# Mixture gather: token numbers spread through memory, tokens split in the front, comparisons on two engines, four banks

**Profiler page.** One profiled execution on the slowest core, in us unless ns is written; L12 is line 12 of the kernel. 1 busy time (PEld: TensorE's weight loads), 2 busy tenths in 40 slices (PEclk: granted clock), 3 DMA queues, 4 the chain that ended last, 5 costly groups with the idle time before them and its releaser, 6 DMA issues. The chain is left out here.

```text
span 1324.1 us, 37503 instructions
## 1 busy us (share of the span) xinstructions
PE 1224.1 (92%) x12902; PEld 982.0 (74%) x12906; DVE 903.8 (68%) x2936; ACT 791.5 (60%) x2217; POOL 789.8 (60%) x900
## 2 busy tenths in 40 slices
PE   5999999997989998999999999999999996988996
PEld 3666666665857887788787788887887875866886
DVE  3788788785674466777778777777777773465455
ACT  3889989896554321666667666666666662545320
POOL 4666655654463204878888888888888972154310
PEclk9999999998989998899999999999999998999998
DMA  8000000000002220000000000000000000001202
GB/s 151 21 0 0 0 1 0 0 1 1 1 25 80 86 85 2 2 2 2 0 0 0 0 0 0 0 0 0 0 0 0 0 1 1 1 25 56 84 28 67
DMA packets 31217, 24.05 MB, mean 18 GB/s; under 512 B 3323, under 2 KB 29724, under 8 KB 31132
## 3 DMA queue, kind: packets, MB, share of 16 engines
q1 hardware_dynamic: 28796, 21.39, 6.0%
q10 hardware_dynamic: 2336, 1.57, 0.7%
HBM read 20.47 MB, written 2.49 MB: 17 GB/s over the span
## 5 line engine op out<-in xcount | busy, mean ns | idle before, releaser
L1707 ACT ACTIVATE f_eo_all<-b_S,b_shift 128x256 f32<-128x256 f32 x512 | 237.3, 482 | 197.4 <-DVE b_shift L1771 197.4
L1508 POOL TENSOR_TENSOR f_eo_all<-f_eo_all,b_r_sum 128x512 f32<-128x512 f32 x256 | 261.0, 1041 | 96.7 <-DVE b_r_sum L1778 96.3
L1771 DVE TENSOR_REDUCE b_shift<-b_S 128x2 f32<-128x512 f32 x256 | 158.8, 682 | 52.0 <-PE b_S L1599 52.0
L236 POOL TENSOR_TENSOR a_prob<-a_prob,a_shift 128x256 f32<-128x256 f32 (+1 forms) x128 | 103.3, 828 | 114.3 <-DVE a_shift L522 114.3
L1608 PE MATMUL b_K<-identity,f_eo_all 128*128 128x128 f32 x1024 | 134.4, 277 | 7.3 <-ACT b_v L1694 3.7
L318 PE MATMUL a_K<-identity,a_prob 128*128 128x128 f32 x768 | 120.7, 282 | 8.4 <-DVE a_o L534 7.9
L1608 PEld LDWEIGHTS b_K<-identity,f_eo_all 128*128 128x128 f32 x1024 | 111.1, 140 | 22.6 <-issue 13.0
L1623 PE MATMUL b_K<-f_eo_all,b_v 128*64 128x256 f32 x1024 | 124.6, 385 | 1.8 <-DVE f_eo_all L1783 1.8
L1707 ACT ACTIVATION_READ_ACCUMULATOR f_eo_all<-b_S,b_shift 128x1 f32 x512 | 108.7, 212 | 0.0
L522 DVE CUSTOM_DVE_ANT_0 a_prob<-a_S,a_bias 128x256 f32<-128x256 f32 x256 | 107.5, 420 | 0.0
L1623 PEld LDWEIGHTS b_K<-f_eo_all,b_v 128*64 128x64 f32 x1024 | 68.2, 136 | 50.2 <-issue 20.6
(11 more groups left out here) (239 smaller groups left out, 3242.7 us busy)
## 6 DMA issues: line engine op xcount, KB each, us to landing
f_w_w_in<-wg SPq DMA_DIRECT2D x32, 128.0 KB, 2.3
f_w_w_in<-wu SPq DMA_DIRECT2D x32, 128.0 KB, 2.3
f_w_w_down<-wd SPq DMA_DIRECT2D x32, 128.0 KB, 2.2
out<-tokens SPq DMA_DIRECT2D x1, 2048.0 KB, 8.7
a_bias<-a_bias_by_distance SPq DMA_DIRECT2D x16, 64.0 KB, 4.1
a_bias<-a_bias_by_distance ACTq DMA_DIRECT2D x16, 64.0 KB, 7.1
b_w_in<-b_wqk SPq DMA_DIRECT2D x1, 768.0 KB, 5.2
b_w_in<-b_wv SPq DMA_DIRECT2D x1, 512.0 KB, 6.0
```

The lines of the kernel that those rows point to most:

```text
L236: last = nc.gpsimd.tensor_tensor(two, two, shift[:, GH * (g % 2):GH * (g % 2) + 2, t:t + 1].broadcast_to([128, 2, cols.stop - cols.start]) ...
L1508: nc.gpsimd.tensor_tensor(prob[at][:, :, :], prob[at][:, :, :], r, ALU.mult).then_inc(s["scaled"], 1)
L1707: last = nc.scalar.activation(prob[at][:, t, :], S[i][:, N * t:N * t + N], ACT.Exp, bias=shift[:, at, t:t + 1], accum_out=total[:, at, t:t ...
L1771: nc.vector.tensor_reduce(shift[:, at, :], S[i][:, :].rearrange("p (t k) -> p t k", t=NH), AX.X, ALU.max, negate=True).then_inc(s["mx"], 1)
```

**Starting point.**

- median of 3 runs: 1326.86 us
- the profiled execution's own time: 1325.88 us
- its span: 1324.1 us
- PE busy: 1224.1 us (92%)
- DVE busy: 903.8 us (68%)
- ACT busy: 791.5 us (60%)
- POOL busy: 789.8 us (60%)
- first gather stage: 374.27 to 403.07 us

**Reference program.**

```python
scores = softmax(einsum('bsd,ed->bse', x, gate_w)).transpose(0, 2, 1)
topk_w, topk_idx = top_k(scores, 32)                      # 16 batches x 16 experts x 32 tokens
x_tok = take_along_axis(x[:, None], topk_idx[..., None], axis=2)
g = einsum('becd,efd->becf', x_tok, Wg)
u = einsum('becd,efd->becf', x_tok, Wu)
eo = einsum('becf,edf->becd', gelu(g) * u, Wd) * topk_w[..., None]
out = zeros.at[topk_idx].add(eo) + shared(x)              # shared: one dense feed-forward for all tokens
```

**Change tried.** The token numbers chosen are cast to BF16 by GpSimd, stored to a buffer in memory, and read back spread over all 128 partitions, in eight transfers of two batches each; the masked copy, the ones of each batch and the matmul that spread them go. The space into which they are read is that of the normalised tokens. The splitting of the tokens into high and low moves from the gather into the shared stage, on GpSimd, between its additions. In the gather, GpSimd makes one of the two comparisons in 10 of the 16 batches, VectorE the other 22 comparisons; there are three sets of one-hot matrices in place of two and four banks of each result in place of two. The split of the first two experts' weights is done between batches. The gathered tokens lie by batch, and the experts stage reads 16 pieces of 32 columns.

```diff
-        sp.dma_start(self.owns[:, :], self.owner).then_inc(s["o_loaded"], 16)
-        sp.dma_start(self.lies[:, :], self.batch).then_inc(s["o_loaded"], 16)
...
-        pool.wait_ge(self.s["o_loaded"], 32)
-        self.nc.gpsimd.tensor_copy(self.of_batch[:, :, :], self.lies[:, :].rearrange("p (b a) -> p b a", a=1).broadcast_to(
-            [128, self.batch.shape[1], 128])).then_inc(self.s["spread"], 1)
...
+class TokenLists:
+
+
+    BATCHES = 2
+
+    def __init__(self, nc, tag, ctx, room, E, CAP, BG, NG):
+        self.nc, self.BG, self.NG, self.slots = nc, BG, NG, E * CAP
+        self.own = ctx.enter_context(nc.sbuf_tensor(tag + "own", [128, NG, CAP], BF16))
+        self.all = room[:, :, :].rearrange("p t d -> p (t d)").bitcast(BF16).rearrange("p (b n) -> p b n", b=NB)
+        self.rows = nc.dram_tensor(tag + "rows", (NG, 128, CAP), BF16)
+        names = ["named", "stored0", "stored1"] + [f"spread{n}" for n in range(NB // self.BATCHES)]
+        self.s = ctx.enter_context(semaphores(nc, tag, " ".join(names)))
+
+    def name(self, pool, token, g):
+        self.nc.gpsimd.tensor_copy(self.own[:, g, :], token[:, g, :]).then_inc(self.s["named"], 1)
+
+    def spread(self, sp):
+        for g in range(self.NG):
+            sp.wait_ge(self.s["named"], g + 1)
+            sp.dma_start(self.rows.ap()[g, :, :], self.own[:, g, :]).then_inc(self.s[f"stored{g}"], 16)
+        for g in range(self.NG):
+            sp.wait_ge(self.s[f"stored{g}"], 16)
+            for b in range(self.BG * g, self.BG * (g + 1), self.BATCHES):
+                row = bass.AP(tensor=self.rows, offset=b * self.slots, ap=[[0, 128], [1, self.BATCHES * self.slots]])
+                sp.dma_start(self.all[:, b:b + self.BATCHES, :].rearrange("p b n -> p (b n)"), row).then_inc(
+                    self.s[f"spread{b // self.BATCHES}"], 16)
+
+    def await_batch(self, eng, b):
+        eng.wait_ge(self.s[f"spread{b // self.BATCHES}"], 16)
...
-        of_expert = sb("of_expert", [128, NG, E, CAP], BF16)
+        lists = TokenLists(nc, tag + "l_", ctx, front.xn_all, E, CAP, BG, NG)
+        xg = sb("xg", [128, NB, 2, E * CAP], F32R)
+        flat = lambda first, last: xg[:, first:last, :, :].rearrange("p b k n -> p (b k n)")
+        xt_hi, xt_lo = (flat(at, at + NB // 4).rearrange("p (b n) -> p b n", b=NB) for at in (0, NB // 4))
+        xs = flat(NB // 2, NB).rearrange("p (b k t d) -> p b k t d", b=NB, k=2, t=NH)
...
+    @blk.sync
+    def _(sp):
+        lists.spread(sp)
...
+        def split(p):
+            tiles = of_pair(p)
+            if p >= NORMS and p % 2 == 0:
+                pool.wait_ge(s["xna"], (p - NORMS) // 2 + 1)
+            if p >= NORMS and p % 2 == 1:
+                pool.wait_ge(s["xnp"], (p - NORMS) // 2 + 1)
+            two = slice(TWO * p, TWO * p + TWO)
+            of_two = xn_all[:, tiles, :].rearrange("p (b t) d -> p b t d", t=NH)
+            nc.gpsimd.tensor_copy(xs[:, two, 0, :, :], of_two).then_inc(s["xsh"], 1)
+            pool.wait_ge(s["xsh"], p + 1)
+            nc.gpsimd.tensor_tensor(xs[:, two, 1, :, :], of_two, xs[:, two, 0, :, :].bitcast(F32), ALU.subtract).then_inc(s["xsl"], 1)
+
+        added = halved = 0
         for p in range(NORMS, PAIRS, 2):
             deviations(p)
             deviations(p + 1)
@@ -802,13 +842,20 @@
             if p >= 4:
                 add(added)
                 added += 1
+        if normed:
+            for p in range(5):
+                split(p)
+            halved = 5
         for p in range(added, PAIRS - 1):
             add(p)
+            for n in range(halved, min(halved + 2, PAIRS)):
+                split(n)
+            halved = min(halved + 2, PAIRS)
+        for p in range(halved, PAIRS):
+            split(p)
         for g in range(NG):
             pool.wait_ge(s["placed"], g + 1)
-            nc.gpsimd.tensor_tensor(of_expert[:, g, :, :],
-                                    token[:, g, :].rearrange("p (a c) -> p a c", a=1).broadcast_to([128, E, CAP]),
-                                    owns[:, :].rearrange("p (e a) -> p e a", a=1).broadcast_to([128, E, CAP]), ALU.mult)
+            lists.name(pool, token, g)
         add(PAIRS - 1)
...
-def gather(nc, tag, ctx, xn_all, of_expert, of_batch, place, xg_hi, xg_lo, weights, E, CAP, BG):
-
+def gather(nc, tag, ctx, xs, lists, place, xg, weights, E, CAP):
+
+    SETS, BANKS = 3, 4
     sb = lambda name, shape, dt=F32: ctx.enter_context(nc.sbuf_tensor(tag + name, shape, dt))
     bank = lambda name: ctx.enter_context(nc.psum_tensor(tag + name, [128, 512], F32))
-    xs_hi = [sb(f"xs_hi{u}", [128, NH, D], F32R) for u in range(2)]
-    xs_lo = [sb(f"xs_lo{u}", [128, NH, D], F32R) for u in range(2)]
-    hot = [[sb(f"hot{u}{half}", [128, E * CAP], F32R) for half in range(NH)] for u in range(2)]
-    XH, XL, TK = ([bank(n + str(u)) for u in range(2)] for n in ("XH", "XL", "TK"))
-    s = ctx.enter_context(semaphores(nc, tag, "hi lo listed hot got outh outl"))
+    hot = [[sb(f"hot{u}{half}", [128, E * CAP], F32R) for half in range(NH)] for u in range(SETS)]
+    XH, XL = ([bank(n + str(u)) for u in range(BANKS)] for n in ("XH", "XL"))
+    s = ctx.enter_context(semaphores(nc, tag, "hot0 hot1 got outh outl"))
     blk = ctx.enter_context(nc.Block())
+    of_pool = lambda b: b % 3 != 0
 
     @blk.sync
     def _(sp):
@@ -1098,58 +1145,55 @@
             weights.load_gates(sp, e, e)
             weights.load_down(sp, e, e)
 
+    def compare(eng, engine, b, half):
+        need(eng, s["got"], b - SETS + 1)
+        return engine.tensor_scalar(hot[b % SETS][half][:, :], lists.all[:, b, :], place[:, half:half + 1], None, ALU.is_equal)
+
     @blk.gpsimd
     def _(pool):
         for b in range(NB):
-            need(pool, s["got"], b - 1)
-            nc.gpsimd.tensor_copy(xs_hi[b % 2][:, :, :], xn_all[:, 2 * b:2 * b + NH, :]).then_inc(s["hi"], 1)
-            pool.wait_ge(s["hi"], b + 1)
-            nc.gpsimd.tensor_tensor(xs_lo[b % 2][:, :, :], xn_all[:, 2 * b:2 * b + NH, :],
-                                    xs_hi[b % 2][:, :, :].bitcast(F32), ALU.subtract).then_inc(s["lo"], 1)
-        for e in range(weights.EARLY):
-            weights.split_low(pool, e, e)
+            if of_pool(b):
+                lists.await_batch(pool, b)
+                compare(pool, nc.gpsimd, b, 1).then_inc(s["hot1"], 1)
+            if b in (6, 11):
+                e = b // 6 - (b == 6)
+                weights.split_low(pool, e, e)
 
     @blk.scalar
     def _(act):
-        for e in range(weights.EARLY):
-            weights.split_high(act, e, 0)
         for b in range(NB):
             act.wait_ge(s["got"], b + 1)
-            nc.scalar.copy(xg_hi[:, :, b, :], XH[b % 2][:, :].rearrange("p (e c) -> p e c", c=CAP)).then_inc(s["outh"], 1)
-            nc.scalar.copy(xg_lo[:, :, b, :], XL[b % 2][:, :].rearrange("p (e c) -> p e c", c=CAP)).then_inc(s["outl"], 1)
+            nc.scalar.copy(xg[:, b, 0, :], XH[b % BANKS][:, :]).then_inc(s["outh"], 1)
+            nc.scalar.copy(xg[:, b, 1, :], XL[b % BANKS][:, :]).then_inc(s["outl"], 1)
+            if b in (3, 7):
+                weights.split_high(act, b // 4, 0)
 
     @blk.vector
     def _(dve):
         for b in range(NB):
-            dve.wait_ge(s["listed"], b + 1)
-            need(dve, s["got"], b - 1)
-            for half in range(NH):
-                last = nc.vector.tensor_scalar(hot[b % 2][half][:, :], TK[b % 2][:, :], place[:, half:half + 1], None, ALU.is_equal)
-            last.then_inc(s["hot"], 1)
+            lists.await_batch(dve, b)
+            if not of_pool(b):
+                compare(dve, nc.vector, b, 1)
+            compare(dve, nc.vector, b, 0).then_inc(s["hot0"], 1)
 
     @blk.tensor
     def _(pe):
-        def tokens_of(b):
-            need(pe, s["hot"], b - 1)
-            nc.tensor.matmul(TK[b % 2][:, :], of_batch[:, b % BG, :], of_expert[:, b // BG, :, :].rearrange("p e c -> p (e c)"),
-                             start=True, stop=True).then_inc(s["listed"], 1)
-
-        tokens_of(0)
+        compared = 0
         for b in range(NB):
-            if b + 1 < NB:
-                tokens_of(b + 1)
-            pe.wait_ge(s["hot"], b + 1)
-            pe.wait_ge(s["lo"], b + 1)
-            need(pe, s["outh"], b - 1)
-            need(pe, s["outl"], b - 1)
-            for out, xs in ((XH[b % 2], xs_hi[b % 2]), (XL[b % 2], xs_lo[b % 2])):
+            pe.wait_ge(s["hot0"], b + 1)
+            if of_pool(b):
+                compared += 1
+                pe.wait_ge(s["hot1"], compared)
+            need(pe, s["outh"], b - BANKS + 1)
+            need(pe, s["outl"], b - BANKS + 1)
+            for k, out in ((0, XH[b % BANKS]), (1, XL[b % BANKS])):
                 for half in range(NH):
-                    last = nc.tensor.matmul(out[:, :], xs[:, half, :], hot[b % 2][half][:, :],
+                    last = nc.tensor.matmul(out[:, :], xs[:, b, k, half, :], hot[b % SETS][half][:, :],
```

(71 more changed lines are left out.)

**Forecast.** The prediction took ScalarE's evictions to bound the changed gathers, in place of VectorE's comparisons. It summed 2 x -7.2, +4, +3 and +0.8 to about -7 us, hence 1319.5 us, 8 times in 10 between 1313 and 1326.5.

**Effect.** About level: a run takes 0.43% more time than it did.

The changed kernel took 1332.42 us (median of 8 runs, 1329.37 to 1336.99) against 1326.62 us for the kernel before beside it (8 runs): ratio 1.0043, 95% interval 1.0028 to 1.0059. It is slower, by about 5.8 us. Run again later beside other kernels it came to 1.0041 (1.0024 to 1.0057).

A forecast was written before the change was run, and what follows sets the result against it.

The forecast's parts named there:

- a rival that would end near 1330 us: Both hand-overs: store then broadcasts through memory take 5 us more than forecast, ending near 1330 us; chance of slower 0.13.
- The gather: Both gather stages: ScalarE's evictions bound them instead of VectorE, 20 to 23.5 us each, a gain of 7.2 us each.
- the prediction's lower bound: Gather: ScalarE's 32 evictions and two weight casts take some 17 us if they overlap, giving a 20 us stage.
- The hand-over: From shared stage into gather: start delayed by splits, store and broadcast issues, +4 us in the first, +3 in the second.
- The eight issues: Hand-over: eight broadcasts issued at 0.4 to 0.5 us each; the shared stage cannot close before the last.
- GpSimd's lag: First shared stage: splits put GpSimd about 2.5 us behind, so the tokens are named near 372 us.
- the store: Hand-over: the store of the token numbers lands after about 2.3 us, before the eight broadcasts are issued.
- The additional barrier: The lists' semaphores add one closing barrier in each feed-forward, 0.4 us each by estimate, +0.8 us in the sum.

**Why the prediction was wrong.**

The prediction was about 7 us faster, 1319.5 us (its terms add up to 6.6 us, which would be 1320.3 us); the kernel became about 5.8 us slower. It also named a rival that would end near 1330 us, a hand-over 5 us longer than forecast at both places. That the kernel ended near there is chance: the hand-overs were shorter than forecast.

**The gather: the step that failed.** The prediction let ScalarE's evictions bound the new gather, at 20 to 23.5 us, and counted GpSimd's ten comparisons as free; no time was ever put on them. They are the main cause of the outcome. One comparison of 512 columns takes 1.83 us on GpSimd (median; 1.71 at the least), against 0.54 us on VectorE, and ten of them with two weight splits are 21.3 us in a row. In seven of the ten batches TensorE starts 0.10 us after GpSimd's comparison ends, and VectorE's had been done for 1.5 us or more. The kernel before has no comparison on GpSimd; two-tensor operations on 512 columns took 1.04 to 1.32 us there, at which ten comparisons and the two splits would have been at most 15.8 us, below what the prediction counted for ScalarE. The true price stood in no row. So the gathers stayed at 28.3 and 26.2 us (28.8 and 29.6 before) instead of gaining 7 us each. With all 32 comparisons on VectorE and nothing else altered they took 6 and 5 us less (22.3 and 21.1 us, inside the predicted 20 to 23.5), ScalarE's evictions followed each other every 0.48 us, near the 0.5 us at which the prediction's lower bound counted them, and the kernel took 1323.73 us against 1327.51 us before the change, a ratio of 0.9971 (0.9956 to 0.9986) in place of 1.0043. Giving the comparisons to GpSimd is what made this change a loss.

The Trainium skill, GPSIMD Engine Reference, section Engine selection, says that GpSimd is about half as fast as VectorE for elementwise work on two inputs, and roughly at line rate with one. The trace is near that for a cast of 512 columns (0.64 us) and far from it for this comparison, which has one tensor input and takes 3.4 times VectorE's time. VectorE's own instructions account for little of it: at 397.34 to 398.74 us VectorE did nothing, and the comparison that ran through that stretch took 1.72 us, against 1.84 us for its neighbour beside VectorE's work and 2.09 us for the longest.

**The hand-over: right in kind, too large.** The prediction said that the shared stage cannot close before SyncE has issued the eighth broadcast, and put +4 and +3 us on it. Measured from the last matmul of the shared expert to the gather's first instruction it is +2.5 and +2.0 us, and +1.8 and +1.4 us to the gather's first matmul of tokens, as the matmul that spread the token numbers is gone. The eight issues took 3.64 us, as put. Mis-sized were GpSimd's lag (its first cast of token numbers came 56.4 us into the stage, not near 58) and the store, which lands in 1.4 us, not 2.3. With seven of the eight broadcasts issued in the gather the hand-overs were 1.5 and 1.4 us shorter, and the ratio 1.0018.

**The experts: left out.** The prediction took no account of the experts reading their tokens in 16 pieces of 32 columns. From the first to the last down-projection the stage went from 66.7 to 68.5 us in both feed-forwards. When it read one piece of 512 columns, with all else as in the change, it took 66.7 us again, and the kernel 1.0007 of the time before; such a kernel reads the slots of one batch in place of those of one expert, so it gives the price of the 16 pieces and not a result that could be used.

**The additional barrier: right.** The release of the new semaphores behind each experts stage was put at 0.4 us; TensorE's gap before the combination went from 2.42 to 2.87 us, and back to 2.48 us when the semaphores were released together.

**The clock of the second combination: not foreseen, not settled.** It took 28.7 us at a granted clock of 1.00 before, 31.6 and 30.8 us (0.90 and 0.95) in two profiles of the changed kernel; behind a gap of TensorE of 2.9 us, the one begins with 4.9 us at a clock of 0.50, the lower level of 1.2 GHz, and the other with 2.0 us. With the semaphores released together the gap was 2.48 us and the combination still 30.2 us (0.95). With all comparisons on VectorE and nothing else altered it was 31.7 us (0.90), in a kernel that was faster than before all the same. Only with the comparisons, the 16 pieces, the broadcasts and the barrier all put right was it 28.6 us (1.00) again. In these profiles up to 3 us of the loss lie here. With one or two profiles of each kernel, no run shows what decides it.

**The sum.** By the profiles before and after the change the gathers fell 10.5 us short of the 14.4 us that they were to gain, of some 13 us between forecast and outcome. With the comparisons on VectorE, one piece for the experts, late broadcasts and one barrier the kernel took 0.9938 (0.9915 to 0.9960) of the time before. The predicted gain of the gathers was there; four costs, of which only two (the hand-over and the barrier) had been priced, ate it. This kernel, too, reads one piece for the experts and so does not compute the reference: what the other three corrections give together was not measured.

**What to carry to other kernels.**

Work that is moved to another engine needs a price of its own, from that engine's rows for the same operation; where there is no such row, the price is unknown and belongs into the range. Ten comparisons at 1.83 us, with two weight splits, made a new bound of 21.3 us on GpSimd where VectorE needed 15.3 us for all 32. When a producer's layout is changed, look at the stage that reads it as well: 8 to 13 ns a matmul over two stages of 192 matmuls cost 3.6 us. Transfers that are issued ahead of a barrier hold it up: eight issues took 3.64 us there, and with seven of the eight issued behind the barrier each hand-over was 1.5 or 1.4 us shorter, as the next stage then waited for the first landing alone.

**What the runs showed of the hardware that was not expected.**

- On GpSimd a comparison of 512 columns with a number per partition (bf16 in, fp32r out) takes 1.83 us, a subtraction of two tensors of that size 1.29 us, a cast 0.64 us.
- On VectorE the same comparison takes 0.54 us from SBUF in bf16 (mean; 0.47 at the least), against 0.745 us from a PSUM bank in fp32. The Trainium skill, VectorE: DVE Perf Modes, section The perf-mode tier table, gives `tensor_scalar` a higher rate for a bf16 source in SBUF than for one in PSUM. The trace agrees in direction; as place and type changed together, no run here separates them.
- With all comparisons on VectorE, 30 of the 32 in the first gather took 0.47 to 0.49 us. The other two took 1.41 and 1.52 us, and each ran into one of GpSimd's two subtractions in that stage (1.37 and 1.55 us) and ended 0.28 us behind it.
- TensorE's fp32r matmuls are 8 to 13 ns longer when the moving side lies in 16 pieces of 128 bytes than in one.
- ScalarE's records of evictions overlap: in a dense row each lasted 0.59 to 0.87 us, at an unaltered distance of 0.48 us.
